# Keeping transposed rows in DRAM, and moving the adds of routed rows, in a feed-forward of a three-layer kernel

## The diff under test

Blocks 2 and 3, transposed once for the router, are kept: the eight copies get eight buffers of their own (in weight buffers that are free then), are stored to a DRAM scratch as they come, and are loaded back into the low half of the block's place, 1 MB each. The high half is split off from there and the low half is written over what was loaded. TensorE's second transposes go, and with them the waits for the two-deep buffer. Adding the routed rows begins in the second late job, up to three row tiles at a time, and ends with the last chunk of the fourth. The statistics of the mixer's first block are taken in the third job's first chunk, and GpSimd computes their roots between gathers.

```diff
+    turned_x = nc.dram_tensor("turned_x", (2, P, KD, D), mybir.dt.float32, kind="Internal").ap()
...
-    tmpT = [nc.alloc_sbuf_tensor_at(f"tmpT{h}", [P, D], F, offset=hT_at + (h * NF + NF - 1) * D * 4) for h in range(2)]
+    spare = [(t[:].tensor.manual_sbuf_range[0], tiles) for t, tiles in ((g_lo[2], 5), (d_lo[2], 3))]
+    tmpT = [nc.alloc_sbuf_tensor_at(f"tmpT{at}_{a}", [P, KD, P], F, offset=at + a * D * 4) for at, tiles in spare
+            for a in range(tiles)]
+    x_raw = [nc.alloc_sbuf_tensor_at(f"x_raw{b}", [P, KD, D], F, offset=at + KD * D * 4)
+             for b, at in enumerate((xs0_at, xs1_at))]
...
+    ROUTED_AT = {(1, 0): (0, 2), (1, 1): (2, 3), (1, 2): (3, 6), (2, 0): (6, 8), (2, 1): (8, 9), (2, 2): (9, 12),
+                 (3, 0): (12, 14), (3, 1): (14, 15), (3, 2): (15, 16)}
+    NEXT_ROWS = (2, 0)
+    ROWS_BY = ROUTED_AT[NEXT_ROWS][1] + 2
...
 SyncE
+                for t in range(2 * TB):
+                    sp.wait_ge(n_cp, nf * 2 * TB + t + 1)
+                    at = slice(t % TB * P, (t % TB + 1) * P)
+                    sp.dma_start(turned_x[t // TB, :, :, at], tmpT[t][:]).then_inc(b_out, 16)
                 sp.wait_ge(n_slot, 2 * (nf + 1))
+                sp.wait_ge(b_out, (nf + 1) * 2 * TB * 16)
                 for j in range(NTL + NS):
                     for piece in range(3):
                         load(piece, NS + j)
+                    if j == RING:
+                        sp.wait_ge(f_gu, (nf * JOBS + SJ) * NF)
+                        sp.dma_start(x_raw[1][:], turned_x[0]).then_inc(b_in[0], 16)
+                sp.wait_ge(e_g, (nf + 1) * SLOTS)
+                sp.wait_ge(e_u, (nf + 1) * SLOTS)
+                sp.dma_start(x_raw[0][:], turned_x[1]).then_inc(b_in[1], 16)
...
 GpSimd
+                    if t == ROWS_BY and PLAN[k + 1:k + 2] == ("mixer",):
+                        for q in range(TB):
+                            pool.wait_ge(l_var, q + 1)
+                            rsqrt_ln(slice(q, q + 1), l_rstd)
...
             def mixer(k):
-                for q in range(TB):
-                    pool.wait_ge(l_var, q + 1)
-                    rsqrt_ln(slice(q, q + 1), l_rstd)
...
 ScalarE
-                        if t >= 2 * TB + 2:
-                            act.wait_ge(n_lg, nf * NT + t - 1)
-                        act.activation(tmpT[t % 2][:], bank[5 + t % 3][:], ACT.Copy).then_inc(n_cp, 1)
+                        act.activation(tmpT[t - 2 * TB][:], bank[5 + t % 3][:].rearrange("p (c t) -> p c t", c=KD), ACT.Copy)\
+                            .then_inc(n_cp, 1)
...
-                    if len(between) > 2:
-                        act.wait_ge(n_lg, (nf + 1) * NT)
...
-                def x_hi(t, bk):
-                    act.wait_ge(b_tp, nf * 2 * TB + t - 2 * TB + 1)
-                    split_hi(xs[(t // TB + 1) % 2][:, 0, :, t % TB * P:(t % TB + 1) * P],
-                             bank[bk][:].rearrange("p (c t) -> p c t", c=KD), b_hi)
+                def x_hi(t):
+                    act.wait_ge(b_in[t // TB - 2], (nf + 1) * 16)
+                    at = slice(t % TB * P, (t % TB + 1) * P)
+                    split_hi(xs[(t // TB + 1) % 2][:, 0, :, at], x_raw[(t // TB + 1) % 2][:, :, at], b_hi)
...
 VectorE
-                        first = (job * NF + c - 2) * 2
-                        for t in range(max(first, 0), min(first + 2, NT)):
+                        for t in range(*ROUTED_AT.get((job, c), (0, 0))):
                             add_routed(t)
-                        if PLAN[k + 1:k + 2] == ("mixer",) and (job, c) == (SJ - 2, NF - 1):
+                        if PLAN[k + 1:k + 2] == ("mixer",) and (job, c) == NEXT_ROWS:
...
 TensorE
-                    if n - 1 in LATE:
-                        pe.wait_ge(b_lo1, nf * 2 * TB + LATE[n - 1] - 2 * TB + 1)
...
-                    if n in LATE:
-                        pe.wait_ge(t_lo, s0 + n + 2)
-                        transpose(XT, xn[:, LATE[n]], b_tp)
...
-                    if job == 0:
-                        pe.wait_ge(f_h, (j0 + SJ) * NF + 2 + H0)
-                        for a in range(2):
-                            transpose((v + 1) % 2 + 2 * a, xn[:, 3 * TB + a], b_tp)
...
-                        if job == 0 and c == 2:
-                            for a in range(2, 4):
-                                pe.wait_ge(b_lo1, nf * 2 * TB + TB + a - 1)
-                                transpose((v + 1) % 2 + 2 * (a % 2), xn[:, 3 * TB + a], b_tp)
```

More of the change, by code:

```diff
@@ L218, in program @@
     r_cmp = ff("r_cmp", [P, NE, NT])
-    hT_at = hT[:].tensor.manual_sbuf_range[0]
-    tmpT = [nc.alloc_sbuf_tensor_at(f"tmpT{h}", [P, D], F, offset=hT_at + (h * NF + NF - 1) * D * 4) for h in range(2)]
+    spare = [(t[:].tensor.manual_sbuf_range[0], tiles) for t, tiles in ((g_lo[2], 5), (d_lo[2], 3))]
+    assert u_lo[2][:].tensor.manual_sbuf_range[1] - spare[0][0] >= 5 * D * 4
+    assert d_lo[2][:].tensor.manual_sbuf_range[1] - spare[1][0] >= 3 * D * 4
+    tmpT = [nc.alloc_sbuf_tensor_at(f"tmpT{at}_{a}", [P, KD, P], F, offset=at + a * D * 4) for at, tiles in spare
+            for a in range(tiles)]
+    x_raw = [nc.alloc_sbuf_tensor_at(f"x_raw{b}", [P, KD, D], F, offset=at + KD * D * 4)
+             for b, at in enumerate((xs0_at, xs1_at))]
     r_in = nc.alloc_sbuf_tensor_at("r_in", [P, SLOTS, NE], F, offset=r_idx[:].tensor.manual_sbuf_range[0])
@@ L334, in program @@
     n_row = sem("n_row")
-    b_tp = sem("b_tp")
+    b_out = sem("b_out")
+    b_in = [sem("b_in2"), sem("b_in3")]
     b_hi = sem("b_hi")
@@ L437, in program @@
     SECOND = (0, 1, 1, 0)
+    ROUTED_AT = {(1, 0): (0, 2), (1, 1): (2, 3), (1, 2): (3, 6), (2, 0): (6, 8), (2, 1): (8, 9), (2, 2): (9, 12),
+                 (3, 0): (12, 14), (3, 1): (14, 15), (3, 2): (15, 16)}
+    NEXT_ROWS = (2, 0)
+    assert [t for at in sorted(ROUTED_AT) for t in range(*ROUTED_AT[at])] == list(range(NT))
+    ROWS_BY = ROUTED_AT[NEXT_ROWS][1] + 2
+    assert TB <= ROUTED_AT[NEXT_ROWS][1] and ROWS_BY - 2 <= ROUTED_AT[(2, 2)][1]
     LOGITS_AT = [range(0, 4), (), range(4, 6), range(6, 8), range(8, 10), range(10, 12)]
@@ L545, in mixer @@
                 sp.wait_ge(t_tp, nf * SLOTS)
-                sp.wait_ge(b_tp, nf * 2 * TB)
                 sp.dma_start(zs[:], w_out.rearrange("a p k n -> p a (k n)")).then_inc(m_wo_raw, 16)
@@ L902, in ffn @@
                     if n in LATE:
-                        x_hi(LATE[n], XT)
+                        x_hi(LATE[n])
                 hidden_hi(SLOTS - 1)
@@ L924, in ffn @@
                         for a in range(TB):
-                            x_hi(3 * TB + a, (v + 1) % 2 + 2 * (a % 2))
+                            x_hi(3 * TB + a)
             def mixer(k):
@@ L1300, in add_routed, with x_lo @@
                         n_add[0] += 1
-                def x_lo(t, bk):
+                def x_lo(t):
+                    b, at = (t // TB + 1) % 2, slice(t % TB * P, (t % TB + 1) * P)
                     dve.wait_ge(b_hi, nf * NT + t + 1 - nm * TB)
-                    lo_half(xs[(t // TB + 1) % 2][:, 1, :, t % TB * P:(t % TB + 1) * P],
-                            bank[bk][:].rearrange("p (c t) -> p c t", c=KD),
-                            xs[(t // TB + 1) % 2][:, 0, :, t % TB * P:(t % TB + 1) * P], b_lo1)
+                    lo_half(xs[b][:, 1, :, at], x_raw[b][:, :, at], xs[b][:, 0, :, at], b_lo1)
                 def first_lo(q):
@@ L1396, in ffn @@
                     if n in LATE:
-                        x_lo(LATE[n], XT)
+                        x_lo(LATE[n])
                 hidden_lo(SLOTS - 1)
@@ L1405, in ffn @@
                             for a in range(TB):
-                                x_lo(3 * TB + a, (v + 1) % 2 + 2 * (a % 2))
+                                x_lo(3 * TB + a)
                             down_lo(NS + NTL + 1)
@@ L1696, in logits @@
                         if t >= 2 * TB:
-                            ins = pe.matmul(bank[4][:, at:at + NE], tmpT[t % 2][:, c * P:(c + 1) * P], wr[:, c],
+                            ins = pe.matmul(bank[4][:, at:at + NE], tmpT[t - 2 * TB][:, c], wr[:, c],
                                             start=(c == 0), stop=(c == KD - 1))
```

## The program it belongs to

```python
def ffn(x):                       # 8 experts of width 352, top 2; x is 1024 x 512 a batch, 2 batches
    shared = silu(x @ Ws_gate) * (x @ Ws_up) @ Ws_down        # width 704
    scores = softmax(x @ W_router)
    topk_vals, topk_idx = top_k(scores, 2)
    combine = einsum('bsk,bske->bse', topk_vals, one_hot(topk_idx, 8))
    h = silu(einsum('td,edh->eth', xf, We_gate)) * einsum('td,edh->eth', xf, We_up)
    routed = einsum('etd,te->td', einsum('eth,ehd->etd', h, We_down), combine)
    return routed + shared
x = x + 0.5 * ffn(layernorm(x))
x = x + mixer(layernorm(x))       # a state-space mixer
x = x + 0.5 * ffn(layernorm(x))
```

## The kernel as it stood

| | us |
|---|---|
| time, median of 3 runs (1524.55 to 1528.92) | 1526.17 |
| the profiled execution's own time | 1527.5 |
| its span | 1525.8 |
| TensorE (PE) busy | 1478.2 (97%) |
| VectorE (DVE) busy | 1035.0 (68%) |
| ScalarE (ACT) busy | 784.4 (51%) |
| GpSimd (POOL) busy | 784.2 (51%) |
| PE's waits for another engine or a transfer, the longest: constants at the start | 6.5 |

### Its profile

The page is one execution under the profiler, slowest core; times in us unless marked ns, Lnnn a source line. Parts: engine busy times, 40 slices in busy tenths (PEclk is TensorE's granted clock), DMA queues, the critical chain, the costliest instruction groups (busy, mean ns, idle before and its releaser), DMA issues. The chain is left out here.

```text
span 1525.8 us, 22698 instructions
## 1 busy us (share of the span) xinstructions
PE 1478.2 (97%) x8434; PEld 1268.3 (83%) x8434; DVE 1035.0 (68%) x1750; ACT 784.4 (51%) x1343; POOL 784.2 (51%) x480
## 2 busy tenths in 40 slices
PE   6999999999999999999999999999999999999999
PEld 5878999998877687788788779778779999999877
DVE  7573665666456798788869869867735566666455
ACT  3313666666522467566556656644125666666311
POOL 3103777777355345645643754652026777776342
PEclk9999999999999999998999999999999999999999
DMA  8032777877544120020011011013315788776253
GB/s 308 28 121 79 258 267 258 282 270 240 188 167 137 43 84 1 29 69 29 14 56 56 1 56 43 20 62 144 106 39 191 263 283 283 272 253 240 69 172 123
DMA packets 70717, 213.78 MB, mean 140 GB/s; under 512 B 8080, under 2 KB 8080, under 8 KB 69712
## 3 DMA queue, kind: packets, MB, share of 16 engines
q1 hardware_dynamic: 48528, 154.66, 29.0%
q0 software_dynamic: 11360, 37.23, 8.2%
q10 hardware_dynamic: 10720, 20.45, 3.7%
HBM read 179.28 MB, written 33.03 MB: 139 GB/s over the span
## 5 line engine op out<-in xcount | busy, mean ns | idle before, releaser
L609 POOL TENSOR_TENSOR g_lo<-g_raw,g_hi 128x1408 fp32r<-128x1408 f32 x54 | 178.9, 3314 | 122.9 <-ACT g_hi L772 120.5
L609 POOL TENSOR_TENSOR u_lo<-u_raw,u_hi 128x1408 fp32r<-128x1408 f32 x54 | 174.3, 3228 | 61.5 <-ACT u_hi L772 61.5
L1801 PE MATMUL bank<-u_hi,xgT 128*128 128x352 f32 x624 | 168.5, 333 | 0.0
L1801 PE MATMUL bank<-g_hi,xgT 128*128 128x352 f32 x624 | 163.4, 324 | 0.0
L1824 PE MATMUL bank<-d_hi,hT 128*128 128x512 f32 (+1 forms) x468 | 159.5, 395 | 3.6 <-DVE hT L1113 3.6
L639 POOL DMA_INDIRECT xg<-token_x,row_of x78 | 86.8, 1112 | 137.1 <-DVE row_of L1258 120.5
L821 ACT ACTIVATE gate<-bank 128x512 f32<-128x512 f32 (+1 forms) x48 | 28.6, 596 | 215.5 <-PE bank L1754 215.5
L693 POOL TENSOR_TENSOR w_hl<-w_raw,w_hl 128x1024 fp32r<-128x1024 f32 x35 | 88.3, 2523 | 95.3 <-ACT w_hl L772 95.3
L1769 PE MATMUL bank<-d_hi,hT 128*128 128x512 f32 (+1 forms) x384 | 127.8, 405 | 4.6 <-DVE hT L1113 4.0
L1275 DVE TENSOR_TENSOR d_lo<-d_raw,d_hi 128x1024 fp32r<-128x1024 f32 x54 | 106.1, 1964 | 28.7 <-ACT d_hi L772 28.7
L1754 PE MATMUL bank<-xs,g_hi 128*128 128x512 f32 (+1 forms) x384 | 120.3, 397 | 4.1 <-DVE X L1449 1.7
(11 more groups left out here) (262 smaller groups left out, 3688.4 us busy)
## 6 DMA issues: line engine op xcount, KB each, us to landing
g_raw<-in_w_gate SPq DMA_DIRECT2D x54, 704.0 KB, 5.9
u_raw<-in_w_up SPq DMA_DIRECT2D x54, 704.0 KB, 6.6
d_raw<-in_w_down SPq DMA_DIRECT2D x54, 512.0 KB, 4.9
w_raw<-in_w_in SPq DMA_DIRECT2D x36, 512.0 KB, 3.5
routed_y<-ys ACTq DMA_DIRECT2D x32, 512.0 KB, 4.5
d_raw<-in_w_down SPq DMA_DIRECT2D x54, 192.0 KB, 5.1
token_x<-xn SPq DMA_DIRECT2D x8, 1024.0 KB, 6.2
X<-in_x SPq DMA_DIRECT2D x4, 1024.0 KB, 9.7
```

Source lines behind the costliest of these rows:

```text
L609: pool.tensor_tensor(half_of(piece, 1, s), raw_at[piece][s % RING][:], half_of(piece, 0, s).bitcast(F), ALU.subtract)\
L1801: ins = pe.matmul(dst[:, 0:FE], xgT[:, n % 2, hx, kc], half_of(piece, hw, NS + j)[:, kc], start=(m == 0), stop=(m == 3 * KD - 1))
```

## Forecast, written ahead of the run

TensorE, busy for 97% of the span, was taken to set the time; 7.1 us of transposes, 3 of waits and 1 for the mixer's rows gave 11 us, 1526.2 to 1515 us, 8 times in 10 between 1510 and 1520.

## On the chip

New time over old: 0.9963, so close to no change.

The changed kernel took 1523.77 us (median of 16 runs) against 1529.93 us for the kernel before (16 runs on the same chip). The ratio is 0.9963, 95% interval 0.995 to 0.9975: faster by 0.37%, 5.7 us, with 3.8 to 7.6 us in the interval. (The two medians alone are 6.2 us apart; the text goes by the ratio.) Forecast were 11 us and a range of 1510 to 1520 us, that is 6.2 to 16.2 us under the 1526.17 us that it started from. The kernel before itself measured 3.8 us more than that with 16 runs, which alone moves the time towards the end of the range. One run of the changed kernel (2434.59 us at a granted clock of 0.554, a slow run) is left out of the ratio; the other 15 took 1519.64 to 1530.73 us.

The account below looks back on a forecast made before the run.

Parts of the forecast that it names:

- the mixer's first rows: Mixer's start: its first rows come late by 2.1 us once; with the roots between the gathers, 1 us is gained.
- I put nothing for it: Added stores and reloads, 1 MB each twice per feed-forward, and ScalarE's and VectorE's splits from SBUF: no cost counted.
- The rival in the forecast: Three row tiles in a row through two buffers, two places per feed-forward: TensorE waits 19 us, 1538 us; slower: 0.03.
- The transposes' price: Routed slots and before the last down chunk: 64 transposes removed, eight times 0.44 and four times 0.89, 7.1 us.
- The same tiles as before, from SBUF: ScalarE and VectorE split the same tiles of x, now from SBUF: nothing put for it.
- follow each other without a gap: Routed stage: TensorE's matmuls have no gap between them, so only what leaves its queue, or its waits, moves the end.
- The waits in the second late jobs: Second shared job of each feed-forward: TensorE waits 1.2 and 2.5 us for the last hidden chunk; 3 of 3.7 gained.

## Looking back

### Why the prediction was wrong

The forecast was 11 us, made of 7.1 us for 64 transposes taken out of TensorE's queue, 3 us for the waits in the two second late jobs ahead of the last hidden chunk (the part of the hidden layer that the last down matmuls read), 1 us for the mixer's first rows, and nothing for what the change adds. Measured were 5.7 us (3.8 to 7.6).

**The main cause of the outcome**, by one trace of each kernel, is that the change takes 12.2 us out of TensorE's stages and puts 6.6 us back. Taken out are 5.8 us of transposes in the routed slots and first late jobs, 5.9 us in the second late jobs, and 0.5 us in a third. Put back are 3.1 us in the fourth late job of the first feed-forward and 3.5 us in the third late job of the last, where the moved routed rows stand on VectorE ahead of what TensorE needs next. TensorE waits 2.05 us there (0.53 before) and 1.67 us (none before), and the granted clock drops from 2.4 to 1.2 GHz within 1.1 us behind each wait, which costs about as much again, 1.7 us. The moved rows alone, with x transposed twice as before, bring waits at the same two places (2.05 and 1.33 us). With row tile 14 moved behind the next chunk the first wait was 0.54 us and its stage 2.45 us shorter. With a 1 MB store of the output also moved away from the gathers of row tile 8, the second wait was gone and its stage 3.5 us shorter than in the change. The total of the stages, 5.6 us less, agrees with the measured time. The part of the clock is less sure than the waits: at the second place two other kernels waited 1.50 and 1.63 us without a fall, and their stage was 1.6 to 1.8 us shorter for it.

**The step that failed** is the sentence on what is added: "I put nothing for it". It asked only about the new transfers and the splits, and not what stands where the routed rows went; the trace has 6.6 us there. The rival in the forecast did ask, but looked at the places with three row tiles in a row; those cost TensorE nothing. Two places with a single row tile between two hidden chunks cost instead: row tile 14, where nothing had stood, and row tile 8, for whose gathered rows VectorE waited 5.62 us while the store of the output went out (2.23 us with that store later).

**The transposes' price** was right in kind and too high by 1.3 us, and for a reason. Pricing them by the distance between starts (0.44 us for four, 0.89 for eight) and not by the 0.27 us of each was sound: the first late jobs gave 1.76 us each, against 1.78. The routed slots gave 1.1 us in each feed-forward instead of 1.76. "The same tiles as before, from SBUF" was not the same work: with one input in PSUM the subtraction took 0.67 to 0.69 us each of 48 times, one of them (0.69 us at 333.25) inside a GpSimd subtraction. With both inputs in SBUF it took 3.17 us four times in 16, while GpSimd was in a subtraction of its own, and 0.68 or 0.69 the other times. The profile's page of the kernel before held a warning: VectorE's subtraction of a weight piece, both inputs in SBUF, took 0.67 us at the least and 2.02 on average. Nor did TensorE's matmuls follow each other without a gap in the routed slots, as the forecast had it: it waited 14 times for VectorE's part of a hidden chunk, 3.6 us in all, and 5.3 us after the change. With the four subtractions in each feed-forward given to GpSimd these waits were 2.2 us and the stage was 1.65 us shorter, more than the 0.6 us that were missing. The Trainium skill has the rule in SBUF — State Buffer, "Who interferes with whom": a VectorE instruction with two SBUF inputs contends with a GpSimd instruction that reads SBUF, and one with at most one SBUF input outside the 2-port modes does not. The traces agree with both halves: 3.17 us beside GpSimd with two inputs in SBUF, 0.69 us beside it with one.

**The waits in the second late jobs** gave 5.9 us, not 3: in the last feed-forward the wait of 2.52 us had a fall of the clock behind it (0.59 from 1468 to 1472.2 us before), worth 1.7 us, and another 0.2 to 0.3 us went with each. The mixer's first rows gave 0.2 us of the 1 us expected.

**A removed wait had a second reader**, and the forecast missed it. The wait for the second transposes also held back 3 MB of loads for the mixer. Free, they leave 20 us earlier and in front of the last store of routed results, and GpSimd's first gather waits 20.6 us instead of 14.0: it starts 9.6 us behind the issue of that store instead of 3.0. With x through DRAM alone and the rows as before, this ate the gain: 1530.24 us, no faster than the kernel before (ratio 1.0008). With these loads held until the stores have landed the same kernel took 1524.33 us (0.9968). In the full change the rows start a job later and TensorE has no wait in that job. So the moved rows, worth little alone (0.9993), let the other half pay; holding the loads does it as well, with two lines.

**Why moving row tile 14, and the store too, gave no time.** By the stages, row tile 14 moved gives 4 us more than the change, and the store 2 us more; the measured ratios (0.9958 and 0.9965 against 0.9963) do not show it. The stages end too early. With row tile 14 moved, VectorE's last four adds take 9.17 us beside GpSimd's subtractions of the mixer's weights, and TensorE then waits 1.18 and 1.06 us for those weights early in the mixer, where the changed kernel does not wait. From the start of slot 27 to the same matmul some 60 us into the mixer this kernel needs 254.85 us, the changed kernel 253.80. So no kernel here shows what the change would give with nothing added, and that part of the account rests on the traces.

Falls of the clock hide the rest. The changed kernel's runs differ by 11 us, from 1519.64 us at a mean granted clock of 0.987 to 1530.73 at 0.982; slot 27 began between 322.8 and 330.0 us in eight traces, with 6.8 to 17.1 us of lower clock before it. An estimate without them is a run's span times its granted clock. Its mean over the runs, each uncertain by about 0.3 to 0.5 us, is 1506.2 and 1507.1 for the kernel before (two sets of runs), 1500.9 for the change, 1500.5 with row tile 14 moved, 1500.0 with the store moved too, 1504.8 with x through DRAM alone, 1504.3 with the moved rows alone, and 1500.7 with x through DRAM and the loads held. It bears out that the held loads give 4 to 5 us and that moving row tile 14 and the store gives little.

**Open** is what the changed kernel takes with the loads held, and whether a shorter late stage makes falls of the clock likelier; neither was tried.

### What to carry to other kernels

When a wait is removed, list every queue that waited on the same event: what it held back will start earlier, in front of something. When work is moved on an engine that is not the bottleneck, check each place it moves to against the bottleneck's next need, a single short instruction in front of it included; a wait there can cost twice, through the clock. Price an instruction anew when its operand moves from PSUM to SBUF beside a busy GpSimd. And when a stage gets shorter but the time does not, look for the same wait in the stage behind it.

### What the runs showed of the hardware

The clock fell behind short waits, but not behind each. In the late jobs of the eight traces TensorE had eleven waits of 1.5 us or more; right behind seven of them (1.67 to 3.51 us) the granted clock was halved for 3.4 us, and behind four (1.50, 1.63, 1.84 and 2.37 us) it stayed at full speed. No fall in these jobs came without such a wait ahead of it. Adding a scalar times a gathered row, also with two inputs in SBUF, took 0.75 us as a rule, about 2.7 us nine times in the eight traces, and 7.29 us once, beside two subtractions of GpSimd of 3.24 and 3.23 us one after the other; so VectorE can stand behind more than one of them.
